# A group norm and attention kernel: the weights are prepared by pairs of heads, and most of them during the first projections and maxima

**Profile.** The page is one execution under the profiler, slowest core; times in us unless marked ns, Lnnn a source line. Parts: engine busy times, 40 slices in busy tenths (PEclk is TensorE's granted clock), DMA queues, the critical chain, the costliest instruction groups (busy, mean ns, idle before and its releaser), DMA issues.

```text
span 3368.5 us, 101092 instructions
## 1 busy us (share of the span) xinstructions
PE 3258.3 (97%) x40728; PEld 2051.6 (61%) x40728; DVE 2313.1 (69%) x4066; ACT 2758.7 (82%) x4094; POOL 2545.6 (76%) x2235
## 2 busy tenths in 40 slices
PE   2899999999999999999999999999999999999998
PEld 1456666666666666666666666666666666666664
DVE  7666776767667676776767767676776767766664
ACT  4688888888888888888888888888888888888885
POOL 5478777777777777777777777777777777777776
PEclk6999999999999999999999999999999999999999
DMA  3487887888788887887888798788787878788786
GB/s 106 92 149 137 160 160 153 159 156 164 148 165 160 148 169 149 162 154 159 160 151 164 150 162 162 150 166 152 161 158 153 158 156 165 145 155 147 142 155 129
DMA packets 1343506, 512.66 MB, mean 152 GB/s; under 512 B 1242432, under 2 KB 1291584, under 8 KB 1343040
## 3 DMA queue, kind: packets, MB, share of 16 engines
q1 hardware_dynamic: 1343040, 506.19, 78.8%
HBM read 69.74 MB, written 33.55 MB: 31 GB/s over the span
## 4 chain that ended last, share of the span: by engine, by line
PE 78%; DVE 7%; POOL 6%; ACT 5%; issue 2%; SPq 1%; DMA 1%; DVEq 0%; ACTq 0%; POOLq 0%
PE G L497 15%; PE F L576 11%; PE G L527 10%; PE G L625 8%; PE O L582 6%; PE M L539 6%; PE O L584 6%; PE O L583 6%; PE S L556 5%; PE S L557 5%; POOL flo L1418 4%; POOL plo L1411 2%; DVE mx L1068 2%; DVE fmx L1058 1%; ACT f L877 1%
## 5 line engine op out<-in xcount | busy, mean ns | idle before, releaser
L1418 POOL TENSOR_TENSOR flo<-f,fhi 128x512 f16<-128x512 f32 x1024 | 1172.6, 1167 | 447.1 <-ACT f L877 401.5
L1411 POOL TENSOR_TENSOR plo<-p,phi 128x512 f16<-128x512 f32 x1024 | 1201.3, 1175 | 332.9 <-ACT p L866 332.6
L1058 DVE TENSOR_REDUCE fmx<-F 128x1 f32<-128x1024 f32 x512 | 626.2, 1223 | 555.1 <-PE F L576 555.1
L1068 DVE TENSOR_REDUCE mx<-M 128x1 f32<-128x512 f32 x1016 | 697.9, 687 | 365.9 <-PE M L539 364.7
L866 ACT ACTIVATE phi<-S 128x512 f16<-128x512 f32 x1024 | 624.8, 610 | 352.8 <-PE S L557 352.5
L497 PE MATMUL G<-xh,wT 128*128 128x512 f16 x3072 | 759.7, 380 | 6.5 <-DVE xh L1032 6.5
L866 ACT ACTIVATE p<-S 128x512 f32<-128x512 f32 x1024 | 626.4, 612 | 0.0
L875 ACT ACTIVATE fhi<-F,fbias 128x1024 f16<-128x1024 f32 x512 | 573.6, 1120 | 14.6 <-DMA fhiT<-fhi 9.3
L877 ACT ACTIVATE f<-F,fbias 128x1024 f32<-128x1024 f32 x512 | 577.9, 1129 | 0.0
L576 PE MATMUL F<-qk 128*128 128x512 f16 x2048 | 526.2, 379 | 1.8 <-ACT f L877 1.8
L582 PE MATMUL O<-vb,phi 128*128 128x65 f16 x4096 | 477.2, 194 | 7.0 <-POOL plo L1411 6.0
(11 more groups left out here) (133 smaller groups left out, 5476.6 us busy)
## 6 DMA issues: line engine op xcount, KB each, us to landing
xin<-in_x_dram SPq DMA_DIRECT2D x64, 512.0 KB, 4.1
qk<-qkhi SPq DMA_DIRECT2D x256, 128.0 KB, 3.3
qk<-qkhi SPq DMA_DIRECT2D x512, 64.0 KB, 2.1
yb<-in_x_dram SPq DMA_DIRECT2D x60, 512.0 KB, 3.9
out_dram<-yb SPq DMA_DIRECT2D x60, 512.0 KB, 3.0
qk<-qklo SPq DMA_DIRECT2D x128, 128.0 KB, 3.2
qk<-qklo SPq DMA_DIRECT2D x256, 64.0 KB, 2.5
fhiT<-fhi SPq DMA_TRANSPOSE x512, 3.2
```

The costliest lines, as they stand in the source:

```text
L1058: nc.vector.tensor_reduce(fmx[:, n % 2:n % 2 + 1], F[:, :], AX.X, ALU.max, negate=True).then_inc(f_max, 1)
L1068: nc.vector.reduce_max(mx2[:, t, half:half + 1], bank[:, :], AX.X).then_inc(reduced, 1)
L1411: nc.gpsimd.tensor_tensor(plo[:, s % 2, :], p32[:, s % 2, :], phi[:, s % 2, :], ALU.subtract).then_inc(plo_done, 1)
L1418: lo = nc.gpsimd.tensor_tensor(flo[:, n % 2, cols], f32[:, cols], fhi[:, n % 2, cols], ALU.subtract)
```

**Starting point.**

- median of 3 runs: 3374.86 us (3372.62 to 3375.32)
- the profiled execution, time: 3370.2 us
- the profiled execution, span: 3368.5 us
- PE busy over the span: 3258.3 us (97%)
- DVE, ACT, POOL busy: 2313.1 us (69%), 2758.7 us (82%), 2545.6 us (76%)
- chain that ended last, share of PE: 78%
- PE busy, 0 to 20, 20 to 40, 40 to 60, 60 to 80 us: 0.00, 6.96, 4.61, 6.88 us
- DVE busy in the same stretches: 10.21, 18.10, 16.36, 17.79 us
- TensorE's granted clock in them: 1.00, 0.76, 0.50, 0.50

**Computes.**

```python
def reference(x, w_qkv, b_qkv, w_proj, b_proj, gamma, beta):
    x_norm = group_norm(x, groups=32, eps=1e-6) * gamma[None, :, None, None] + beta[None, :, None, None]
    qkv = jnp.einsum('oc,bchw->bohw', w_qkv, x_norm) + b_qkv[None, :, None, None]
    q, k, v = jnp.split(qkv, 3, axis=1)            # each reshaped to b, 8, 64, 1024
    attn = jnp.einsum('bhdn,bhdm->bhnm', q, k) * 64 ** -0.5
    attn = softmax(attn, axis=-1)
    out = jnp.einsum('bhnm,bhdm->bhdn', attn, v).reshape(b, c, h, w)
    proj = jnp.einsum('oc,bchw->bohw', w_proj, out) + b_proj[None, :, None, None]
    return x + proj
```

**Change tried.** The tiles are ordered by pair (key, query, value) and prepared in four groups: pair 0, pairs 1 and 2, pair 3, and the output projection. Only pair 0's three tiles are prepared ahead of the normalising of the first image; the products with gamma and beta of pairs 1 and 2 begin there too, and the rest of them follows among the first projections. Pair 3 and the output projection follow among the first sixteen maxima. The rows of the values' norms and biases (`diag`, then eight matmuls with ones, then two copies) move behind the eighth maximum, and from VectorE to ScalarE. Both halves of a transposed tile go to one bank and leave it in one copy on ScalarE; VectorE copies none. The factors that balance queries against keys are computed by group. The first image is loaded behind three tiles of weights in place of eight. The loop itself is not changed.

```diff
-        gamma_r, beta_r = (xs[:, i * C:(i + 1) * C] for i in range(2))
+        rows = fhiT[:, 0:2, :, :].rearrange("p a b n -> p (a b n)").bitcast(F32)
+        gamma_r, beta_r = (rows[:, i * C:(i + 1) * C] for i in range(2))
...
-        TILE_ORDER = [*range(2 * CT, 3 * CT), *range(2 * CT), *range(3 * CT, 4 * CT)]
+        TILE_ORDER = [t for j in range(PAIRS) for t in (CT + j, j, 2 * CT + j)] + [*range(3 * CT, 4 * CT)]
+        PAIR_GROUPS = ((0, 1), (1, 3), (3, 4))
+        PROJ = len(PAIR_GROUPS)
+        GROUPS_OF_TILES = [range(3 * a, 3 * b) for a, b in PAIR_GROUPS] + [range(3 * CT, WT)]
+        def by_pair(tile):
+            return tile[:, 0:3 * CT].rearrange("p (j c) -> p j c", c=3)
+        def group_of(pair):
+            return [a <= pair < b for a, b in PAIR_GROUPS].index(True)
...
+        def turned_bank(i):
+
+            bank = F[:, i % 2 * BANK:(i % 2 + 1) * BANK] if i < 3 * CT else O[i % 2][:, :]
+            return bank.bitcast(F16).rearrange("p (w k n) -> p w k n", w=2, k=CT)
...
-            for i in range(WN):
+            load_w(0)
+            sp.dma_start(beta_r, beta.rearrange("(a c) -> a c", a=1).broadcast_to([P, C])).then_inc(s_row, 16)
+            for i in (1, 2):
                 load_w(i)
+            for which, kind in enumerate((1, 0, 2)):
+                sp.dma_start(by_pair(bload)[:, :, which], b_qkv[kind * C:(kind + 1) * C].rearrange("(t p) -> p t", p=P),
+                             allow_slow_non_contiguous=True).then_inc(s_bload, 16)
+            sp.dma_start(bload[:, 3 * CT:WT], b_proj.rearrange("(t p) -> p t", p=P),
+                         allow_slow_non_contiguous=True).then_inc(s_bload, 16)
             for t in range(CT):
                 sp.dma_start(xin[:, t, :], x_d[0, t]).then_inc(x_loaded[t], 16)
-            for i in range(WN, WT):
+            for i in range(3, WT):
                 load_w(i)
...
-            def transpose_weights(tiles, lo_banks):
+            def transpose_weights(tiles):
 
                 for i in tiles:
                     pe.wait_ge(s_wlo, i + 1)
                     if i >= 2:
 
-                        pe.wait_ge(s_wtev_hi, i - 1)
-                        pe.wait_ge(s_wtev_lo, i - 1)
-                    for dst, src in ((F[:, i % 2 * BANK:(i % 2 + 1) * BANK], whi), (lo_banks[i % 2][:, :], wlo)):
+                        pe.wait_ge(s_wtev, i - 1)
+                    dst = turned_bank(i)
+                    for part, src in enumerate((whi, wlo)):
                         for k in range(CT):
-                            mm = nc.tensor.transpose(dst[:, 0:C // 2].bitcast(F16)[:, k * P:(k + 1) * P],
-                                                     src[:, i % RING, k * P:(k + 1) * P], ident16[:, :])
+                            mm = nc.tensor.transpose(dst[:, part, k, :], src[:, i % RING, k * P:(k + 1) * P], ident16[:, :])
                     mm.then_inc(s_wtr, 1)
 
+            def first_maxima(tiles):
+                for i in tiles:
+                    max_tile(0, i, (M, S)[i % 2], buffers=2)
 
             pe.wait_ge(s_const, 1)
-            pe.wait_ge(s_diag, 1)
-            for j in range(2 * CT):
-                mm = nc.tensor.matmul((M, S)[j // CT][:, (j % CT) * P:(j % CT + 1) * P], ones32,
-                                      diag[:, j, :], start=True, stop=True)
-            mm.then_inc(s_rows, 1)
-            transpose_weights(range(0 * CT, 1 * CT), G)
-            pe.wait_ge(s_rowcp, 1)
+            transpose_weights(GROUPS_OF_TILES[0])
             mean_matmul(0, gn_ps)
-            transpose_weights(range(1 * CT, 2 * CT), G)
             var_matmul(0, gn_ps)
-            transpose_weights(range(2 * CT, 3 * CT), G)
-            pe.wait_ge(s_wtev_hi, 3 * CT)
-            pe.wait_ge(s_wtev_lo, 3 * CT)
+            pe.wait_ge(s_wtev, 3)
             for group in range(4):
                 wait(pe, qk_lo, group - 1)
                 project_qk(0, group, 0, parts=1, first=(group == 0))
+                if group >= 2:
+                    transpose_weights(GROUPS_OF_TILES[1][3 * group - 6:3 * group - 3])
             for mt in range(NT):
                 if mt % 4 == 0:
                     pe.wait_ge(qk_lo, 3 + mt // 4)
                 project_v(0, mt, G[mt // 4], parts=1)
 
-            pe.wait_ge(s_filled, 1)
             pe.wait_ge(k_hi, HI_PLACED)
             pe.wait_ge(k_lo, LO_PLACED)
             pe.wait_ge(var_read, 1)
-            for i in range(STEPS):
-                max_tile(0, i, (M, S)[i % 2], buffers=2)
-                if i % 4 == 3:
-                    transpose_weights([3 * CT + i // 4], O)
-            pe.wait_ge(s_wtev_hi, WT)
-            pe.wait_ge(s_wtev_lo, WT)
+            first_maxima(range(0, 4))
+            transpose_weights(GROUPS_OF_TILES[2])
+            first_maxima(range(4, 8))
+            pe.wait_ge(s_diag, 1)
+            pe.wait_ge(v_ready, 2)
+            for j in range(2 * CT):
+                mm = nc.tensor.matmul(G[j // CT][:, (j % CT) * P:(j % CT + 1) * P], ones32,
+                                      diag[:, j, :], start=True, stop=True)
+            mm.then_inc(s_rows, 1)
+            first_maxima(range(8, STEPS))
             max_transpose(0)
-            wait(pe, v_ready, 2)
+            pe.wait_ge(s_rowcp, 1)
             for part in range(3):
                 queries_keys(1, 0, part)
+            transpose_weights(GROUPS_OF_TILES[PROJ])
+            pe.wait_ge(s_wtev, WT)
...
+                if pair < PAIRS and group == 0:
+                    act.wait_ge(s_scaled, group_of(pair) + 1)
...
-            def squares(g):
-                for i in range(CT * g, CT * g + CT):
-                    t = TILE_ORDER[i]
+            def squares(tiles):
+                for i in tiles:
                     act.wait_ge(s_wg, i + 1)
                     if i >= 1:
                         act.wait_ge(s_n2, i)
                     nc.scalar.activation(scrap2, w_gam[:, i % WN, :], ACT.Square,
-                                         accum_out=n2[:, t:t + 1]).then_inc(s_n2, 1)
-            def weights_hi(g):
+                                         accum_out=n2[:, i:i + 1]).then_inc(s_n2, 1)
+            def weights_hi(g, tiles):
                 act.wait_ge(s_f, g + 1)
-                for i in range(CT * g, CT * g + CT):
-                    t = TILE_ORDER[i]
+                for i in tiles:
                     if i >= RING:
 
                         act.wait_ge(s_wtr, i - RING + 1)
                     nc.scalar.activation(whi[:, i % RING, :], w_gam[:, i % WN, :], ACT.Copy,
-                                         scale=fsc[:, t:t + 1]).then_inc(s_whi, 1)
-            def evac_weights(g):
-                for i in range(CT * g, CT * g + CT):
+                                         scale=fsc[:, i:i + 1]).then_inc(s_whi, 1)
+            def evac_weights(tiles):
+                for i in tiles:
                     t = TILE_ORDER[i]
                     act.wait_ge(s_wtr, i + 1)
-                    bank = F[:, i % 2 * BANK:(i % 2 + 1) * BANK]
-                    src = bank[:, 0:C // 2].bitcast(F16).rearrange("p (k n) -> p k n", k=CT)
-                    nc.scalar.copy(wT[:, 0, :, t * P:(t + 1) * P], src).then_inc(s_wtev_hi, 1)
-                    if g == 3:
-                        src = O[i % 2][:, 0:C // 2].bitcast(F16).rearrange("p (k n) -> p k n", k=CT)
-                        nc.scalar.copy(wT[:, 1, :, t * P:(t + 1) * P], src).then_inc(s_wtev_lo, 1)
-            squares(0)
-            weights_hi(0)
-            squares(1)
-            evac_weights(0)
-            weights_hi(1)
-            squares(2)
-            evac_weights(1)
-            weights_hi(2)
-            squares(3)
-            evac_weights(2)
+                    nc.scalar.copy(wT[:, :, :, t * P:(t + 1) * P], turned_bank(i)).then_inc(s_wtev, 1)
+            first, then, last, proj = GROUPS_OF_TILES
+            squares(first)
+            weights_hi(0, first)
+            squares(then[0:3])
+            evac_weights(first)
+            squares(then[3:6])
             for t in range(CT):
                 x_hi(0, t)
-            weights_hi(3)
-            act.wait_ge(s_scaled, 1)
-            for group in range(4):
-                evac_qk(0, group)
+            evac_qk(0, 0)
+            weights_hi(1, then[0:4])
+            evac_qk(0, 1)
+            evac_qk(0, 2)
+            evac_weights(then[0:2])
+            weights_hi(1, then[4:6])
+            evac_weights(then[2:3])
+            evac_qk(0, 3)
+            evac_weights(then[3:6])
+            squares(last)
             evac_v(0, 0, G[0])
             evac_v(0, 1, G[1])
-            evac_weights(3)
+            weights_hi(2, last)
+            act.wait_ge(s_vsc, 1)
+            act.wait_ge(s_const, 1)
+            for j in range(2 * CT):
+                col = vsc[:, j:j + 1] if j < CT else by_pair(bias)[:, j - CT, 2:3]
+                made = nc.scalar.activation(diag[:, j, :], ident32[:, :], ACT.Copy, scale=col)
+            made.then_inc(s_diag, 1)
```

(209 more changed lines are left out.)

7 lines of the change are left out of this document (2 added, 5 removed).

**Effect.** Change in run time: -0.51%.

The kernel after takes 3356.15 us (median of four runs, 3355.06 to 3358.69) against 3374.53 us for the kernel before beside it: ratio 0.9949, 95% interval 0.9936 to 0.9961, that is 13 to 22 us less. The execution profiled here took 3356.1 us, with a span of 3354.4 us against 3368.5 us before (there the profiled execution took 3370.2 us, 4.3 us less than the median it is compared with). Times in this document are medians of several executions; starts and durations come from one trace of each kernel.

What follows compares the result with a forecast made beforehand. VectorE was taken to limit the stretch ahead of normalising, every microsecond of earlier loop start coming off the end. 36 us gained in front and some 24 us given back made -12 us: 3363 us, range 3352 to 3374.

Steps and rivals of the forecast that it cites:

- The bound: Ahead of normalising: VectorE is the limit, busy some 16 to 18 of every 20 us from 20 us on.
- The gain in front: Ahead of normalising: VectorE loses work and normalising begins at about 35 us instead of 70.75, 36 us gained.
- the low halves: Ahead of normalising: VectorE loses nine of twelve low halves, 7 us.
- What is given back: Between the begin of normalising and the loop's first scores: moved work returns, some 24 us.
- The projections: Six transposes of pairs 1 and 2 between and behind the last projections, with ScalarE's copies: 6 us.
- Among the maxima: VectorE gets low halves, factors and beta products, 7 to 8 us, and TensorE the rows, 4 us.
- VectorE's own work: Among the maxima: three low halves, factors and four beta products, 7 to 8 us.
- behind the rows: Among the maxima: TensorE gets the rows of norms and biases, 4 us.
- The tail behind the last reduction: Output projection's products, squares, norms, halves, transposes and copies before the loop may start: 8 us behind the last maximum.
- The 2 us for a lower clock of TensorE: Between normalising and the loop: TensorE at its lower clock (0.5 between 40 and 80 us before) costs 2 us.
- the rows as the gate of the tail: Behind the maxima: output projection's products (5.7 us on GpSimd) begin only behind the rows; the tail follows, 8 us.

**Why the prediction was right, and where it missed.**

**The main cause.** The start that runs once ahead of the loop is shorter by 13.2 us (first scores at 99.02 us for 112.21 us), and the loop behind it is unchanged (3188.6 us in both traces). Ahead of the normalising VectorE's queue lost 31.2 us of work, 53.5 us down to 22.3, and normalising begins 38.4 us earlier. About half of the 13.2 us is overlap: with the nine tiles of pairs 1 to 3 put back ahead of the normalising, and GpSimd's memsets held until the image was normalised, the loop began at 105.40 us, 6.4 us later (4.5 us for pairs 1 and 2, 1.9 us for pair 3; starts in two traces can differ by 0.6 us with the same code). The remaining 6.8 us go with what that kernel kept: the output projection's tiles and the rows of norms among the maxima, the copies merged on ScalarE, the new order of tiles and factors, and memsets that no longer fall on the normalising. The last is an estimate of 1.1 us: the first two normalising instructions of the kernel before, beside the memsets, took 2.08 us, and 1.00 us in the kernel after. Leaving the rows out of the kernel before moved its loop by 2.3 us; how the rest divides was not tried.

**The bound: right.** The prediction said that VectorE limits the stretch ahead of the normalising and that each microsecond there comes off the end if it is not given back. VectorE was busy for 53.5 of 70.75 us, and loading the first image behind eight tiles of weights, as before, left the loop's start where it was (98.86 us). In five of seven kernels (the kernel after and six variants of it or of the kernel before) the time fell by as much as the loop began earlier, to within 0.8 us; in the two others, with four executions each, it fell by 3 and 5 us more.

**The gain in front: right.** Forecast 36 us, measured 38.4. One item was missing from the list of what VectorE loses there, the four beta products of the output projection (2.8 us), and the low halves fell by 5.1 us for 7, since the three that are left took 1426 ns each.

**What is given back: right in sum, not in every term.** Forecast 24 us, measured 25.2. The terms as listed (6, 7 to 8, 4, 8 and 2 us) add up to 27 or 28; they come to 24 only if the 3.7 us that the tail already took before are taken off, which the prediction does not say. The projections cost 4.7 us for a forecast of 6, and 0.9 us were lost between them and the first reduction. Among the maxima it was 13.2 us, for 11 to 12: VectorE's own work grew by 8.6 us for 7 to 8 (beta products 5.3 us, low halves of pair 3 2.1 us, factors), and its waits by 4.6 us, of which 2.4 stood behind pair 3's transposes and only 1.35 behind the rows, to which the prediction gave 4. The tail behind the last reduction is 10.0 us for a forecast of 8. That the sum came within 1.2 us is in part luck: these misses have both signs. The 2 us for a lower clock of TensorE can only be held against the tail, where its twelve matmuls took 1.4 us more than before.

**The step that failed: the rows as the gate of the tail.** The prediction had the output projection's products begin only behind the rows, and the whole tail hang on that. With the rows left out and those products made ahead of the memsets, the norms of the output projection's tiles were ready at 78.7 us, 6.8 us before the last reduction ended; the tail was still there, 12.3 us long for 10.0, and the loop began only 1.3 us earlier. In the kernel after those norms were ready on GpSimd at 87.3 us, and VectorE took them up at 89.1 us, behind the last reduction. From there the trace shows the order of the queues holding the end: the next pair's twelve projection matmuls stand on TensorE ahead of the four transposes (4.16 us at a granted clock of 0.78, for 2.76 us at 1.00 before), and four copies of about 1 us on ScalarE (3.76 us) end the wait. No run moved those matmuls or copies, so what another order would give is not shown.

**A theory made after the result.** Having seen the result I held that work moved off the front comes back almost in full, and expected the nine tiles put back to cost 5.5 us. They cost 10.4 us. With GpSimd's memsets kept off the normalising it was 6.4 us: the number was missed by 1 us, but of a gain of 13.2 us that is half and not little. Laid in line, pairs 1 and 2 take 9.3 us although VectorE's halves are six instructions: ScalarE waits for factors, VectorE for high halves, TensorE for copies, each for 1 to 2 us. Among the projections the same waits fall beside other work, and the stretch grows by 4.7 us.

**The size.** 3363 us was forecast and 3356.15 measured, a change of 18.4 us for 12. Of the 6 us between, 1.2 lie in the start and 0.9 behind the loop's last copy of maxima, where the kernel after is that much shorter (66.8 us for 67.7 to the end of the span). The other 4.3 us are in no stage that the traces show to be shorter: the two profiled spans differ by 14.1 us, since the profiled execution of the kernel before was 4.3 us faster than its median, and a kernel whose loop starts at the same point as the kernel after came out 12.6 us below the kernel before. The interval, 13 to 22 us, holds 14.1 as well as 18.4; what stands behind the difference stays open.

**To carry to other kernels.**

Work in a start that runs once is cheap where engines already wait for each other and dear in front of everything: sort it by what the first useful step needs, and do not expect the whole shift to be left (here 13.2 of 38.4 us, about a third). Before forecasting a tail, write down the order of the last engine queue: the rows looked like the gate, and leaving them out gave 1.3 us, while the matmuls and copies queued behind the maxima fill 8 of the tail's 10 us. When an experiment moves work in time, look at what idle-time work of other engines it now meets: beside eight memsets the normalising took 12.2 us for 10.7, in a run that was meant to measure something else, and with them held back the loop began 4.0 us earlier.

**What the hardware showed that I had not expected.**

GpSimd's memsets slowed VectorE's normalising although the two touch different tiles. These are the rows of the kernel with nine tiles ahead of the normalising, first with the memsets beside it, then with the memsets held back (instruction, count, busy us, mean ns). Of the first group's four instructions with two inputs, two ran beside the memsets and two behind them.

```profile
L1055 DVE TENSOR_SCALAR xs<-xin,gn 128x512 f32<-128x512 f32 x4 | 3.9, 1026 | 0.0
L1061 DVE TENSOR_TENSOR xh<-xs,xh 128x512 f16<-128x512 f32 x4 | 2.6, 680 | 0.0
```

```profile
L1061 DVE TENSOR_TENSOR xh<-xs,xh 128x512 f16<-128x512 f32 x4 | 2.6, 688 | 1.8 <-ACT xh L884 1.8
L1055 DVE TENSOR_SCALAR xs<-xin,gn 128x512 f32<-128x512 f32 x4 | 2.0, 543 | 0.0
```

The instruction with one input took 1026 ns for 543, that with two inputs 680 for 688 (1.27 us for two of them beside the memsets, 1.29 us behind). The Trainium skill, page "SBUF — State Buffer", section "SBUF: two separate sides", says that a VectorE instruction in a two-port mode and a GpSimd instruction lock the port pair that they share against each other, and that a VectorE instruction with two SBUF inputs does so only against a GpSimd instruction that reads SBUF; the memsets have no input in the rows, and the two groups above agree with both halves of that. That this instruction with one input ran in a two-port mode is not shown by any row. The beta products, with two inputs, fit it too: 0.70 us alone, 1.47 us beside GpSimd's products, which read, and 0.70 us beside the memsets in the kernel after with the rows of norms left out.

TensorE's granted clock was 0.76, 0.50 and 0.50 between 20 and 80 us of the kernel before; with the rows left out (their sixteen matmuls of 32 bits at 22 us, and the diagonals and copies on VectorE) it was 1.00 in all three stretches. The transposes there were no faster for it: between 26 and 68 us they took 303 ns each before and 307 to 312 ns without the rows. The projections' last 42 matmuls took 11.0 us for 11.8, and the loop began 2.3 us earlier in all.
